# State-space scan: thirteen states by VectorE and three by GpSimd in every chunk, stepped decays two per scan, gates in other places

## The chip, the cores and the metric

One Trainium2 chip, one core. The time is that of one execution on the device in microseconds; a kernel's time is the median of its runs. Engines are named PE (TensorE), DVE (VectorE), ACT (ScalarE), POOL (GpSimd) and SP (SyncE, which only starts transfers here).

## The reference, cut to what matters

The program is a small vision tower: patch embedding and four pairs of a mixing layer and a feed-forward layer, on 32 images of 17 tokens and 256 features. The change lies in the second mixing layer, a state-space model with 512 inner channels (four chunks of 128 partitions) and 16 states per channel:

```python
x_conv = silu(conv(x_ssm) + conv_b)
delta = softplus(x_conv)
A_d = exp(delta[..., None] * -exp(A_log))      # one decay per token, channel and state
Bx = x_conv * x_conv
def step(h, inp):
    a_t, bx_t, c_t = inp
    h = a_t * h + bx_t[..., None]
    y = c_t * jnp.sum(h, axis=-1)              # the sum over 16 states
    return (h, y)
...
y = y_ssm * silu(res) + D * x_conv
return y @ W_out.T
```

For every channel and state there is a recurrence over the 17 tokens of an image; y is the sum of the 16 states, gated and projected back to 256 features.

## The kernel before, in words

Every engine has one instruction stream written out by hand, and the streams wait for each other through counting semaphores. In the scan stage a "plane" is one state of one chunk: 128 partitions by 544 tokens. There are 4 x 16 = 64 planes, made in two ways.

- **Scanned planes.** ACT writes the decays of a plane into one of two PSUM pairs of banks (`decay`, L1238; plane k waits for scan k-2). DVE runs one scan instruction over them (L1697) into a ring of eight planes (`RINGS`), waiting for `m_a` (the decay) and, from the ninth plane on, for `m_sum` (PE has summed the plane that held the slot). `SCANNED[c]` planes of chunk c go this way: 13, 13, 12, 12.
- **Stepped planes.** `STEPPED = (3, 4)` states of chunks 0, 1 (group 0) and of chunks 2, 3 (group 1). ACT writes their decays into SBUF (`decay_stepped`, L1245), one between two ordinary decays, all of them during chunks 0 and 1. POOL then steps through the 17 tokens for a whole group at once: one copy (L1043), and for each of 16 further tokens a multiply (L1045) and an add (L1046), each waiting for the one before. Group 0 waits for six stepped decays (`m_ap`) and for the squares of chunks 0 and 1 (`m_bx`); group 1 stands behind group 0 on POOL. The end of a group is `m_hp`.

PE sums planes in PSUM by a matmul with half an identity (`plane_sum`, L453 in the trace, two calls a plane that the trace shows as four instructions). `scanned_sums` waits for each scan, `stepped_sums` for POOL's group. Chunks 0 and 2 share a pair of banks, and so do 1 and 3; a chunk's first plane waits until DVE has read the pair's last sum (`m_t1`). PE's order is: scanned planes of chunks 0 and 1, stepped planes of 0 and 1, scanned planes of 2, six scanned planes of 3, the stepped planes of 2 and of 3, three more scanned planes of 3, the projections of chunks 0 and 1 (`project_out`, L647), the last three planes, the projection of chunk 2 and, when the last gate is done, of chunk 3.

DVE puts its gates between its scans. `gate_res(c)` (L1675) closes the residual's branch and frees its banks. `gate_y(c)` has three instructions: it multiplies the summed chunk by x (L1684, waiting for `m_y_ps`, or for all of `m_sum` in the last chunk), by the residual's gate (L1686), and adds D x (L1687). It runs behind the fourth and seventh scan of chunk 2 (for chunks 0 and 1), behind the tenth of chunk 3 (for chunk 2) and at the end. `tanh_res` (L1251) on ACT waits for PE's projections of the residual. Behind the stage `add_out` adds the result to the residual stream (L1517) and the normalisation and the next layer follow.

Of the kernel before, what the change touches and what calls it, by code (L numbers as in the profile page):

```python
# [33 lines left out]
ROT = 32  # L34
INNER = 4
STATE = 16
STEPPED = (3, 4)
SCANNED = [STATE - STEPPED[c // 2] for c in range(INNER)]
SCAN0 = [sum(SCANNED[:c]) for c in range(INNER + 1)]
RINGS = 8  # L40
# [75 lines left out]
def build(nc, dram, out, stop=99):  # L116
    CONST, const_np = constants()
    ctx = ExitStack()
    with ctx:
        sems = {}  # L120

        def sem(name):
            if name not in sems:
                sems[name] = ctx.enter_context(nc.semaphore(name))
            return sems[name]
# [53 lines left out]
        def carve(region, start, sizes):  # L179

            got = []
            for dims in sizes:
                n = int(np.prod(dims))
                v = region[:, start:start + n]
                if len(dims) == 2:
                    v = v.rearrange("p (a b) -> p a b", a=dims[0])
                if len(dims) == 3:
                    v = v.rearrange("p (a b c) -> p a b c", a=dims[0], b=dims[1])
                got.append(v)
                start += n  # L190
            return got, start
# [24 lines left out]

        PAIR = [2 * n * TOK for n in STEPPED]
        (cv, xc, delta, bx, sres, hs_ring, st0, st1), mend = carve(
# [70 lines left out]
        def half(a, s):  # L289
            return a[:, HALF * s:HALF * (s + 1)]  # L290
# [160 lines left out]
        def _(pe):  # L451
# [137 lines left out]
            if stop >= 3:  # L589
                norm_T("n1")  # L590
                pe.wait_ge(sem("ld_m"), 48)

                def project_in(m, b):

                    for s in range(2):
                        for c in range(KD):
                            last = mm(PS[:, b + s, 0:HALF], w_in[:, c, 128 * m:128 * m + 128], half(xT[:, c, :], s),
                                      c == 0, c == KD - 1)
                    last.then_inc(sem("m_x"), 1)

                for m in range(INNER):
                    project_in(m, 2 * m)
                pe.wait_ge(sem("m_in"), 4)
                pe.wait_ge(sem("m_taps"), 1)
                for s in range(2):
                    rows = xpad[:, INNER - 1, :].rearrange("p (b t) -> p b t", b=BATCH)[:, 16 * s:16 * s + 16, :]
                    for k in range(4):
                        last = mm(PS[:, 2 + s, 0:HALF].rearrange("p (b t) -> p b t", t=SEQ),
                                  taps[:, 128 * k:128 * k + 128], rows[:, :, k:k + SEQ], k == 0, k == 3)
                last.then_inc(sem("m_conv3"), 1)  # L610
                project_in(4, 4)
                project_in(5, 6)
                for m in (6, 7):
                    pe.wait_ge(sem("m_res"), m - 5)
                    project_in(m, 4 + 2 * (m % 2))

                def plane_sum(c, plane, n):

                    for s in range(2):
                        last = mm(PS[:, 4 + 2 * (c % 2) + s, 0:HALF], half_ident, half(plane, s), n == 0, n == STATE - 1)  # L620
                    return last

                def scanned_sums(c, planes, shift=0):

                    for n in planes:
                        k = SCAN0[c] + n
                        if n == 0 and c < 2:
                            pe.wait_ge(sem("m_res"), 3 + c)
                        if n == 0 and c >= 2:
                            pe.wait_ge(sem("m_t1"), c - 1)  # L630
                        pe.wait_ge(sem("m_hs"), k + 1)
                        plane_sum(c, hs_ring[:, k % RINGS, :], n + shift).then_inc(sem("m_sum"), 1)

                def stepped_sums(c, first):

                    g = c // 2
                    pe.wait_ge(sem("m_hp"), g + 1)
                    for n in range(STEPPED[g]):
                        last = plane_sum(c, stepped[g][:, 2 * n + c % 2, :], first + n)
                    if c < INNER - 1:  # L640
                        last.then_inc(sem("m_y_ps"), 1)

                def project_out(c, tiles):

                    for i in tiles:
                        o = PS[:N[i], 4 + i // 2, D * (i % 2):D * (i % 2) + D] if i < 4 else PS[:N[i], 0, 0:D]
                        last = nc.tensor.matmul(o, cv[:, c, T0[i]:T0[i] + N[i]], w_out[:, c, :], start=c == 0 and i % 2 == 0,  # L647
                                                stop=c == INNER - 1, skip_group_check=True)
                        if c == INNER - 1:
                            last.then_inc(sem("sum_ps"), 1)  # L650

                scanned_sums(0, range(SCANNED[0]))
                scanned_sums(1, range(SCANNED[1]))
                stepped_sums(0, SCANNED[0])
                stepped_sums(1, SCANNED[1])
                scanned_sums(2, range(SCANNED[2]))
                scanned_sums(3, range(6))
                stepped_sums(2, SCANNED[2])
                stepped_sums(3, 6)
                scanned_sums(3, range(6, 9), STEPPED[1])  # L660
                pe.wait_ge(sem("m_t1"), 3)
                pe.wait_ge(sem("m_y"), 2)
                project_out(0, range(4))
                project_out(1, range(4))
                scanned_sums(3, range(9, SCANNED[3]), STEPPED[1])
                pe.wait_ge(sem("m_y"), 3)
                project_out(2, range(4))
                for c in range(3):
                    project_out(c, [4])
                pe.wait_ge(sem("m_y"), INNER)  # L670
                project_out(3, range(TILES))
# [314 lines left out]
        def _(pool):  # L986
# [38 lines left out]
            if stop >= 3:  # L1025
# [11 lines left out]
                for g in range(2):  # L1037
                    now = lambda t: (st0, st1)[g].rearrange("p (n q t) -> p n q t", n=STEPPED[g], t=SEQ)[:, :, :, t]
                    b_t = lambda t: bc(bx_flat.rearrange("p (g q t) -> p g q t", g=2, t=SEQ)[:, g, :, t].unsqueeze(1),
# [80 lines left out]
        def _(act):  # L1120
# [81 lines left out]
            if stop >= 3:  # L1202
# [38 lines left out]
                def decay_stepped(g, z):  # L1241

                    c, n = 2 * g + z // STEPPED[g], z % STEPPED[g]
                    act.wait_ge(sem("m_delta"), c + 1)
                    A(later(stepped[g][:, 2 * n + c % 2, :]), later(delta[:, c, :]), ACT.Exp,  # L1245
                      scale=al[:, c, SCANNED[c] + n:SCANNED[c] + n + 1]).then_inc(sem("m_ap"), 1)
# [6 lines left out]
                for c in range(INNER):  # L1253
                    for n in range(SCANNED[c]):
                        decay(c, n)
                        if c == 0 and n == 1:
                            act.preload_act_table_set("exp_and_others")
                            tanh_res(0)
                            tanh_res(1)
                        if c == 0 and n in (4, 6):  # L1260
                            tanh_res(n // 2)
                        if c < 2 and 2 <= n < 2 + 2 * STEPPED[c]:
                            decay_stepped(c, n - 2)

            if stop >= 4:
                def high1(q):
# [11 lines left out]
                for C in range(C1):  # L1278
                    e, c = C // F1C, C % F1C
# [134 lines left out]
        def _(dve):  # L1414
# [117 lines left out]
            if stop >= 1:  # L1532
# [6 lines left out]
                for i in range(TILES):  # L1539
                    n = N[i]  # L1540
# [4 lines left out]
                for i in range(TILES):  # L1545
                    n = N[i]
# [8 lines left out]
            if stop >= 2:  # L1555
# [6 lines left out]
                for i in range(TILES):  # L1562
                    n, w = N[i], WIDTH[i]
# [61 lines left out]
            if stop >= 3:  # L1625
# [65 lines left out]
                for c in range(INNER):  # L1691
                    for n in range(SCANNED[c]):
                        k = SCAN0[c] + n
                        dve.wait_ge(sem("m_a"), k + 1)
                        if k >= RINGS:
                            dve.wait_ge(sem("m_sum"), k - RINGS + 1)
                        V.tensor_tensor_scan(hs_ring[:, k % RINGS, :], across(2 * (k % 2)), bx[:, c, :], 0.0,  # L1697
                                             ALU.mult, ALU.add).then_inc(sem("m_hs"), 1)
                        if c == 0 and n == 1:
                            gate_res(0)  # L1700
                            gate_res(1)
                        if c == 0 and n in (4, 6):
                            gate_res(n // 2)
                        if c == 2 and n in (3, 6):
                            gate_y(n // 3 - 1)
                        if c == 3 and n == 9:
                            gate_y(2)
                gate_y(3)
                add_out("m", [4, 4, 5, 5, 0], "n1f", 2)
# [176 lines left out]
            if stop >= 7:  # L1886
# [7 lines left out]
                for n in range(4):  # L1894
                    c = n % 2
# [186 lines left out]
```

## Time and profile before

| what | us |
|---|---|
| median of 3 runs | 878.39 (872.41, 878.77, 878.39) |
| the profiled execution | 876.2 |
| its span, first to last instruction | 874.1 |
| PE busy in it | 776.4 (89%) |
| DVE busy | 483.8 (55%) |
| ACT busy | 354.1 (41%) |
| POOL busy | 342.4 (39%) |

The span is the trace's; the execution's own time has 2.1 us around it. All times in the rows below are counted from the start of the span. The scan stage lies between about 137 us (the first scan is at 140.17) and 237 us. An engine's share over the whole span says little about this stage: what counts in it is which engine waits for which.

### The profile page before, as it was taken

How to read it: one execution, taken by the hardware profiler on the slowest of the kernel's cores; microseconds unless marked ns; L12 is line 12 of the kernel's file. 1: busy time of each engine (PE TensorE's matmuls, PEld its weight loads, DVE VectorE, ACT ScalarE, POOL GpSimd, SP SyncE). 2: the span in 40 equal slices, each digit the busy share in tenths (PEclk: the TensorE clock that was granted, in tenths of full speed). 3: DMA queues.
4: the chain of work that ended last, by engine and by line, in shares of the span. 5: the costliest groups of instructions: out<-in, count | busy, mean ns of one | idle time of the engine just before them, and what ended most of it. 6: DMA issues, size and time to landing. Idle time of an engine off the chain costs nothing.

```text
span 874.1 us, 15633 instructions
## 1 busy us (share of the span) xinstructions
PE 776.4 (89%) x6353; PEld 685.4 (78%) x6353; DVE 483.8 (55%) x940; ACT 354.1 (41%) x704; POOL 342.4 (39%) x300
## 2 busy tenths in 40 slices
PE   4889886977999999999998799879999999999457
PEld 3676655755889999999986477678999999998345
DVE  0264559977464233333356767366565756544875
ACT  0122238724146666655522144354444444423120
POOL 0430010997064444444213666263345543402430
PEclk9899997997979999999998859989999999999659
DMA  9500040000003362212041000011422232000000
GB/s 374 195 0 2 1 193 0 1 0 1 1 1 116 132 230 97 78 69 97 2 171 46 1 2 2 1 55 41 157 73 73 74 131 87 2 1 1 3 4 25
DMA packets 11702, 55.47 MB, mean 63 GB/s; under 512 B 2450, under 2 KB 3428, under 8 KB 7536
## 3 DMA queue, kind: packets, MB, share of 16 engines
q1 hardware_dynamic: 11632, 54.49, 17.0%
q8 instruction: 50, 0.82, 0.4%
q14 instruction: 20, 0.16, 0.1%
HBM read 53.90 MB, written 0.58 MB: 62 GB/s over the span
## 4 chain that ended last, share of the span: by engine, by line
PE 68%; DVE 14%; POOL 8%; ACT 4%; issue 3%; DMA 2%; SPq 1%; DVEq 0%; POOLq 0%; ACTq 0%
PE PS L453 65%; POOL bc L1046 4%; POOL bc L1045 3%; PE PS L802 1%; DMA bc<-w_tok_dram 1%; DMA ring<-ws_dram 1%; PE PS L647 1%; DVE bc L1639 1%; DVE st L1430 1%; PE PS L470 1%; DVE bc L1697 1%; DVE xn L1451 1%; DVE bc L1770 1%; POOL rstd L1000 1%; DVE h L1517 1%
## 5 line engine op out<-in xcount | busy, mean ns | idle before, releaser
L453 PE MATMUL PS<-bc_r 128*128 128x272 f32 x1568 | 308.4, 290 | 4.5 <-DVE bc_r L1509 3.0
L453 PEld LDWEIGHTS PS<-bc_r 128*128 128x128 f32 x1568 | 251.9, 189 | 5.7 <-DVE bc_r L1509 3.0
L453 PE MATMUL PS<-bc_r,ring_r 128*128 128x272 f32 x784 | 225.4, 290 | 0.0
L453 PE MATMUL PS<-bc 32*32 32x68 f32 (+12 forms) x2006 | 154.5, 324 | 45.9 <-DVE bc L1948 14.6
L453 PEld LDWEIGHTS PS<-bc 32*32 32x32 f32 (+9 forms) x2006 | 110.1, 161 | 83.4 <-issue 17.4
L453 PEld LDWEIGHTS PS<-bc_r,ring_r 128*128 128x128 f32 x784 | 148.7, 190 | 0.0
L1056 POOL TENSOR_TENSOR ring_r<-ring,bc_r 128x512 fp32r<-128x512 f32 x64 | 87.2, 1365 | 98.6 <-ACT bc_r L1271 97.6
L1090 POOL TENSOR_TENSOR ring_r<-ring,bc_r 128x768 fp32r<-128x768 f32 x44 | 83.5, 1900 | 102.6 <-ACT bc_r L1353 101.6
L1737 DVE TENSOR_TENSOR bc_r<-w_in,bc_r 128x544 fp32r<-128x544 f32 x64 | 47.3, 742 | 120.4 <-ACT bc_r L1293 120.2
L453 PE MATMUL PS<-ring_r,bc_r 128*128 128x272 f32 x512 | 100.9, 292 | 1.1 <-issue 0.6
L1000 POOL TENSOR_TENSOR rstd<-var,cst 119x3 f32<-119x3 f32 (+3 forms) x16 | 14.1, 898 | 203.8 <-DVE var L1437 176.1
L453 PEld LDWEIGHTS PS<-ring_r,bc_r 128*128 128x128 f32 x512 | 82.4, 192 | 1.7 <-issue 1.7
L1855 DVE TENSOR_TENSOR w_in<-w_in,PS 128x272 f32<-128x272 f32 x88 | 38.5, 437 | 81.3 <-ACT w_in L1377 81.1
L453 PE MATMUL PS<-bc,misc 128*128 128x272 f32 x256 | 67.6, 421 | 11.7 <-POOL bc L1046 9.6
L1292 ACT ACTIVATE w_in<-PS,w_b 128x544 f32<-128x544 f32 x64 | 45.7, 714 | 76.5 <-PE PS L453 76.5
L453 PE MATMUL PS<-ring_r 128*128 128x272 f32 x256 | 75.0, 293 | 0.0
L1862 DVE TENSOR_TENSOR bc_r<-w_in,bc_r 128x272 fp32r<-128x272 f32 x88 | 74.5, 846 | 0.1
L1377 ACT ACTIVATE w_in<-PS 128x272 f32<-128x272 f32 x88 | 34.9, 397 | 95.1 <-PE PS L453 93.4
L453 PEld LDWEIGHTS PS<-bc,misc 128*128 128x128 f32 x256 | 50.6, 202 | 28.3 <-POOL bc L1046 10.5
L1697 DVE TENSOR_TENSOR_SCAN bc<-PS,bc 128x544 f32<-128x544 f32 x50 | 59.9, 1266 | 0.5 <-ACT PS L1238 0.5
L1271 ACT ACTIVATE bc_r<-ring 128x512 fp32r<-128x512 f32 x64 | 39.8, 630 | 29.5 <-PE PS L647 24.8
L453 PEld LDWEIGHTS PS<-ring_r 128*128 128x128 f32 x256 | 49.0, 192 | 0.0
(257 smaller groups left out, 1009.0 us busy)
## 6 DMA issues: line engine op xcount, KB each, us to landing
ring<-ws_dram SPq DMA_DIRECT2D x11, 1536.0 KB, 6.6
ring<-ws_dram SPq DMA_DIRECT2D x16, 1024.0 KB, 4.9
bc<-w_cat_dram SPq DMA_DIRECT2D x1, 3080.0 KB, 16.5
bc<-weight_row SPq DMA_DIRECT2D x8, 272.0 KB, 5.5
bc<-w_o_dram SPq DMA_DIRECT2D x2, 1024.0 KB, 14.3
ring<-w_all_dram SPq DMA_DIRECT2D x8, 256.0 KB, 5.3
bc<-patches_dram SPq DMA_DIRECT2D x1, 1632.0 KB
w_in<-w_in_dram SPq DMA_DIRECT2D x1, 1024.0 KB, 5.8
```

What stands on the lines that cost most here:

```text
L453: return nc.tensor.matmul(dst, lhsT, rhs, start=start, stop=stop)
L1045: link(nc.gpsimd.tensor_tensor(now(t), now(t), now(t - 1), ALU.mult))
L1046: ins = nc.gpsimd.tensor_tensor(now(t), now(t), b_t(t), ALU.add)
L1056: nc.gpsimd.tensor_tensor(lo1[:, q % RING1, :], raw1[:, q % RING1, :], as_f32(hi1[:, q % RING1, :]), ALU.subtract).then_inc(sem("w_lo"), 1)
L1090: nc.gpsimd.tensor_tensor(lo2[:, q % RING2, :], raw2[:, q % RING2, :], as_f32(hi2[:, q % RING2, :]), ALU.subtract).then_inc(sem("w_lo"), 1)
L1271: A(hi1[:, q % RING1, :], raw1[:, q % RING1, :], ACT.Copy).then_inc(sem("w_hi"), 1)
L1292: A(halves(act_f1[:, C % 3, :]), both(b), ACT.Relu, bias=w_b1[:, e, c:c + 1])
L1377: A(sil[:, u % 3, :], PS[:, 2 * (u % 2), 0:HALF], ACT.Silu).then_inc(sem("f2_s"), 1)
L1697: V.tensor_tensor_scan(hs_ring[:, k % RINGS, :], across(2 * (k % 2)), bx[:, c, :], 0.0, ALU.mult, ALU.add).then_inc(sem("m_hs"), 1)
L1737: V.tensor_tensor(h1[:, 2 * (C % SLOTS1) + LO, :], act_f1[:, C % 3, :], as_f32(h1[:, 2 * (C % SLOTS1) + HI, :]), ALU.subtract).then_inc(se ...
L1855: V.tensor_tensor(act_f2[:, u % 3, :], sil[:, u % 3, :], PS[:, 2 * (u % 2) + 1, 0:HALF], ALU.mult).then_inc(sem("f2_g"), 1)
L1862: V.tensor_tensor(half(h2[:, 2 * (C % SLOTS2) + LO, :], s), act_f2[:, u % 3, :], as_f32(half(h2[:, 2 * (C % SLOTS2) + HI, :], s)), ALU.sub ...
```

## The change

`STEPPED` becomes `(3, 3)`: chunks 2 and 3 too have thirteen scanned and three stepped states. ACT issues two stepped decays behind each of three ordinary ones, instead of one behind each of six (or eight). On DVE the gates of chunks 0 and 1 go behind the sixth and ninth scan of chunk 2, and the gate of chunk 2 behind the ninth scan of chunk 3. On PE five instead of six scanned planes of chunk 3 stand ahead of the stepped sums, four behind them, then two between the projections of chunks 0 and 1, and two behind these.

```diff
-STEPPED = (3, 4)
+STEPPED = (3, 3)
...
                 scanned_sums(2, range(SCANNED[2]))
-                scanned_sums(3, range(6))
+                scanned_sums(3, range(5))
                 stepped_sums(2, SCANNED[2])
-                stepped_sums(3, 6)
-                scanned_sums(3, range(6, 9), STEPPED[1])
+                stepped_sums(3, 5)
+                scanned_sums(3, range(5, 9), STEPPED[1])
                 pe.wait_ge(sem("m_t1"), 3)
                 pe.wait_ge(sem("m_y"), 2)
                 project_out(0, range(4))
+                scanned_sums(3, range(9, 11), STEPPED[1])
                 project_out(1, range(4))
-                scanned_sums(3, range(9, SCANNED[3]), STEPPED[1])
+                scanned_sums(3, range(11, SCANNED[3]), STEPPED[1])
...
-                        if c < 2 and 2 <= n < 2 + 2 * STEPPED[c]:
-                            decay_stepped(c, n - 2)
+                        if c < 2 and 2 <= n < 2 + STEPPED[c]:
+                            decay_stepped(c, 2 * (n - 2))
+                            decay_stepped(c, 2 * (n - 2) + 1)
...
-                        if c == 2 and n in (3, 6):
+                        if c == 2 and n in (5, 8):
                             gate_y(n // 3 - 1)
-                        if c == 3 and n == 9:
+                        if c == 3 and n == 8:
                             gate_y(2)
```

## Rows read from the trace of the kernel before

**Rows 1.** The page: busy time, share of the span and instructions of each engine.

```profile
PE 776.4 (89%) x6353; PEld 685.4 (78%) x6353; DVE 483.8 (55%) x940; ACT 354.1 (41%) x704; POOL 342.4 (39%) x300
```

**Rows 2.** Timeline of PE: start, length, what, count, idle before and its releaser.

```profile
214.57 11.86 PE L453 MATMUL PS<-bc,misc 128*128 128x272 f32 x44 [5.77 <-POOL bc L1046]
226.27 3.62 PE L647 MATMUL PS<-w_out,bc 128*119 128x256 f32 x16
229.73 2.91 PE L453 MATMUL PS<-bc,misc 128*128 128x272 f32 x12
232.48 5.34 PE L647 MATMUL PS<-w_out,bc 128*119 128x256 f32 x24
```

**Rows 3.** Timeline of DVE behind the stage: the first residual adds.

```profile
236.56 0.76 DVE L1517 TENSOR_TENSOR h<-PS,h 119x256 f32<-119x256 f32 x2 [1.58 <-PE PS L647]
```

**Rows 4.** Timeline of POOL: both copies, two multiplies in the second group, its last add.

```profile
152.88 0.53 POOL L1043 COPY bc<-bc 128x192 f32<-128x192 f32 x1 [33.50 <-ACT bc L1245]
...
179.97 0.64 POOL L1043 COPY bc<-bc 128x256 f32<-128x256 f32 x1
...
200.47 0.75 POOL L1045 TENSOR_TENSOR bc<-bc 128x256 f32<-128x256 f32 x1
...
202.50 0.75 POOL L1045 TENSOR_TENSOR bc<-bc 128x256 f32<-128x256 f32 x1
...
213.44 1.08 POOL L1046 TENSOR_TENSOR bc<-bc 128x256 f32<-128x256 f32 x1
```

**Rows 5.** Timeline of DVE: scans, the first and the third output gate.

```profile
149.18 2.51 DVE L1697 TENSOR_TENSOR_SCAN bc<-PS,bc 128x544 f32<-128x544 f32 x2 [0.47 <-ACT PS L1238]
...
152.21 27.37 DVE L1697 TENSOR_TENSOR_SCAN bc<-PS,bc 128x544 f32<-128x544 f32 x23
184.71 0.72 DVE L1684 TENSOR_TENSOR bc<-PS,bc 128x544 f32<-128x544 f32 x1 [5.13 <-PE PS L453]
...
194.47 17.81 DVE L1697 TENSOR_TENSOR_SCAN bc<-PS,bc 128x544 f32<-128x544 f32 x15
220.06 0.72 DVE L1684 TENSOR_TENSOR bc<-PS,bc 128x544 f32<-128x544 f32 x1 [7.77 <-PE PS L453]
```

**Rows 6.** Timeline of ACT: stepped decays (L1245), an ordinary decay (L1238), a tanh.

```profile
143.37 0.72 ACT L1245 ACTIVATE bc<-bc,m_small 128x512 f32<-128x512 f32 x1
143.98 0.69 ACT L1238 ACTIVATE PS<-bc,m_small 128x512 f32<-128x512 f32 x1
...
147.33 0.62 ACT L1251 ACTIVATE bc<-PS 128x544 f32<-128x544 f32 x1 [1.44 <-PE PS L453]
147.85 0.71 ACT L1245 ACTIVATE bc<-bc,m_small 128x512 f32<-128x512 f32 x1
...
152.03 0.71 ACT L1245 ACTIVATE bc<-bc,m_small 128x512 f32<-128x512 f32 x1
```

**Rows 7.** DVE's groups, 184 to 195 us: count, busy us, mean ns, idle.

```profile
L1687 DVE SCALAR_TENSOR_TENSOR bc<-bc,m_small 128x544 f32<-128x544 f32 x2 | 3.0, 1516 | 0.1
L1686 DVE TENSOR_TENSOR bc<-bc 128x544 f32<-128x544 f32 x2 | 1.8, 884 | 0.1
```

**Rows 8.** The same groups, 219 to 236 us, where POOL is idle.

```profile
L1687 DVE SCALAR_TENSOR_TENSOR bc<-bc,m_small 128x544 f32<-128x544 f32 x2 | 1.6, 785 | 0.1
...
L1686 DVE TENSOR_TENSOR bc<-bc 128x544 f32<-128x544 f32 x2 | 1.4, 724 | 0.1
```

**Rows 9.** Windows: length, busy PE, PEld, DVE, ACT, POOL, granted clock, DMA.

```profile
193.20:195.70 2.50, 0.64 (x3) 0.19 (x1) 2.50 (x3) 0.00 (x0) 2.34 (x3) 1.00 0.00 0
197.30:200.50 3.20, 3.20 (x8) 2.35 (x8) 3.20 (x4) 1.80 (x3) 2.96 (x4) 0.50 0.00 0
...
214.60:217.60 3.00, 3.00 (x7) 2.30 (x8) 0.00 (x0) 0.00 (x0) 0.00 (x0) 0.50 0.00 0
217.80:238.00 20.20, 20.20 (x94) 16.61 (x93) 8.29 (x13) 0.14 (x1) 0.00 (x0) 1.00 0.00 1
```

**Rows 10.** Windows: the stage behind the scan.

```profile
262.00:450.00 188.00, 187.59 (x1481) 186.48 (x1481) 66.82 (x96) 108.41 (x179) 74.85 (x56) 1.00 0.27 96
```

## The prediction

> **What bounds the kernel now.** I read four views in this order. First the page: the span is 874.1 us and TensorE is busy for 89% of it [rows 1], so a saving of another engine counts only where TensorE stands still for it. The program touches the state-space scan alone, so next the timeline of TensorE in that stage: four pieces from 214.57 us hold the end of the scan [rows 2], and the first piece begins after 5.77 us of idleness that GpSimd's line 1046 ended. The residual add that hands the stage on starts at 236.56 us [rows 3].
>
> Third, GpSimd's timeline: its chain of 2 x 33 instructions begins at 152.88, released by ScalarE's last stepped decay of the first two chunks (line 1245), goes into the second group at 179.97 and ends at 213.44 + 1.08 = 214.52 [rows 4]. It has no gap between its ends: **GpSimd's chain sets when TensorE may start its last piece**. Fourth, VectorE and ScalarE. VectorE, which scans the other states, stands idle 5.13 us before the first output gate and 7.77 us before the third [rows 5], both waits for sums that wait for GpSimd. So VectorE has 12.9 us to give.
>
> After the stage TensorE is busy for 187.59 of 188 us [rows 10]: what the scan stage gains is handed on whole. No transfer, no queue of SyncE and no other stage is edited.
>
> **The change, part by part.**
>
> *Two stepped decays per scan.* ScalarE's instructions follow each other every 0.61 us (143.37 to 143.98) [rows 6]. Now a stepped decay follows each ordinary one; then two do, so the six of the first group are out after three scans instead of six. The third pair still stands behind the third tanh (line 1251), which TensorE releases at 147.33 in either order [rows 6]. Behind it come 147.33 + 0.52 = 147.85 and 148.46, where the sixth was at 152.03. GpSimd starts 3.57 us earlier, at 149.31.
>
> The price lies on VectorE. Three ScalarE instructions take 1.84 us and a scan's pitch is 1.19 (17.81/15) [rows 5], so a pair can hold back a scan by 0.66. In chunk 0 I follow it: the fourth ordinary decay moves from 143.98 to 144.59, the fifth to 146.43, the sixth to 149.07; scans three to seven wait, but 0.47 us of waiting was there already [rows 5], and the scan of 152.21 [rows 5] comes at 152.76: 0.55 late. In chunk 1 ScalarE leads by most of a scan; the three pairs cost 0.17 + 0.67 + 0.64 = 1.5, and I add 0.1 for rounding. VectorE reaches the end of chunk 1 2.15 us later; bounds are 0.6 (all absorbed) and 3.9 (six pairs at 0.66).
>
> *GpSimd steps three states of chunks 2 and 3, not four.* The second group then has the size of the first, which took 179.97 - 152.88 = 27.09 us [rows 4]. The second took 34.55; undisturbed, a step of 2.03 (200.47 to 202.50) [rows 4] gives 16 x 2.03 + 0.72 = 33.2, so 1.35 us went where VectorE's gates ran beside it. I keep that 1.35 (bounds 0 and 2.7). Its end: 149.31 + 27.09 + 27.09 + 1.35 = 204.84.
>
> *VectorE scans thirteen.* One scan more in each of chunks 2 and 3, two at 1.19. The gates move: the first behind the sixth scan of chunk 2 instead of the fourth, the second behind the ninth instead of the seventh, the third behind the ninth of chunk 3 instead of the tenth. Count from the four scans of chunk 2 that ended at 184.71 - 5.13 = 179.58 [rows 5]: now at 181.7, and the two further at 184.1. By then TensorE has the sums of the first gate (GpSimd's first group ends at 176.4, chunk 1's last plane at 178, three planes of 0.92 us each, so 180.8): **the 5.13 us wait is gone**. A gate beside GpSimd takes 0.72 + 0.88 + 1.52 us by its three lines [rows 5, 7]: 3.1 each. So 187.2; three scans, 190.7; second gate, 193.8; nine scans to the fifth of chunk 3, 204.5. Behind these gates only scans are queued, and TensorE's sums of chunk 2, which need the first gate's first instruction (bank reuse); TensorE catches up at 0.92 a plane against 1.19. The ring of eight does not hold VectorE: the gate comes before the first scan that needs its bank emptied.
>
> The Trainium skill (GPSIMD Engine Reference, 8. Key points) says that a VectorE instruction with two SBUF inputs contends with GpSimd; the trace agrees for line 1687 and half for line 1686 [rows 7, 8], and if both lines of both gates doubled as line 1687 does, the sum below would be 9.4 instead of 10.8.
>
> *TensorE's order.* The stepped sums of chunks 2 and 3 lose a plane each and the scanned ones gain it; one plane moves from before GpSimd's release to after it, so behind the release there are still 14 planes, and the eight projections between are only split differently. Nothing is added. A plane is four matmuls; 12 take 2.75 (229.73 to 232.48) and 16 of the projection 3.46 (226.27 to 229.73) [rows 2]. Before the release it needs the plane of the fifth scan of chunk 3: 204.5 + 0.92 = 205.4. GpSimd is there at 204.9, so **TensorE's last piece starts at 205.4 instead of 214.57: 9.2 us**.
>
> *The clock in that piece.* 44 matmuls took 11.70 where 44 x 2.75/12 = 10.08: 1.6 us went to the lower clock, granted 0.50 (1.2 GHz) in 214.6 to 217.6 behind the idleness, and 1.00 after [rows 2, 9]. In the new order TensorE works until 205.4 with gaps of some 0.3 us and one of 2 us near 194, so I expect full clock there: 1.6 more (bounds 0 and 1.6). The third gate finds its sums at 208.3 and VectorE free at 209.2; the four scans behind it end at 216.2, and TensorE wants the first of them at 216.3, when it ends at 212.6. This order hides gate and scans behind 14 planes; without that cover the scans would cost 1.19 each.
>
> **Sum**: 9.2 + 1.6 = 10.8 us. The profiled execution took 876.2 us (874.1 of span and 2.1 around it), so 865.4; it lies 2.2 under the median of the runs shown, 878.39, against which it is 867.6. As the three runs lie between 872.41 and 878.77 I put the forecast between these two, 866.5.
>
> **Rivals.**
>
> *A: the clock falls once on the path.* A gap of 2.5 us or so in TensorE (busy 0.64 of 193.2 to 195.7) was followed by 0.50 in 197.3 to 200.5 [rows 9], and the new order still has a gap there. Half clock makes a plane 1.8 us, over the scan's 1.19, so TensorE falls behind and arrives late, or the last piece has such a stretch. Either costs up to 1.6: gain 9.2, 867.0 to 869.2. The Trainium skill (TensorE: Matmul & The Clock Gate, Part 1: The HAM clock gate) calls the lower rate the default, lifted by activity; by that rule every gap of the new order can bring it back, and the trace agrees at 197.3 [rows 9].
>
> *B: VectorE is late.* If all six pairs cost 0.66 and the gates 3.5, it is 2.5 us later at the fifth scan of chunk 3; gain 10.8 - 2.5 = 8.3, or 6.7 with A as well: 867.9 to 871.7. GpSimd with its 1.35 doubled ends at 206.2 and lies inside that. For it: the pairs are the one new wait. Against: 12.9 us of idleness stand against 2.15 us of delay and 2.4 of added scans.
>
> *C: the earlier start does not come*, because another release of GpSimd than the sixth stepped decay counts. Then only the smaller group is saved, 34.55 - 28.44 = 6.1, with or without the clock's 1.6: 868.5 to 872.3. Against: the row of the first copy names line 1245 as its releaser [rows 4].
>
> *D, slower: the whole last piece runs at the lower clock.* 56 matmuls of sums and 30 of projections at full rate are 19.3 us; before they took 1.6 more, 20.9, and doubled they take 38.6: 17.7 lost, less 9.2 is 8.5 slower, 884.7 to 886.9. As each microsecond at half rate loses half of itself, it decides from 10.8 / 0.5 = 21.6 us at 1.2 GHz on the path, here or in the stage behind. For it: low stretches follow idleness. Against: in both read here TensorE was at work and full clock came back [rows 9].
>
> **How the numbers follow.** The forecast 0.55 (864 to 868), A 0.2, B 0.13, C 0.08, D 0.04. One per cent, 8.8 us, is about what a measurement can tell from no change; the line is at 869.6. All of the forecast but its scatter, most of A and a part of B lie below: faster 0.70. Slower by over 1% is D alone, 0.04; the rest, 0.26, lies within 1%. The range: at the bottom the lowest run less the sum, 872.41 - 10.8 = 861.6, rounded to 861; at the top B and C, 872.5. That leaves out D and the ends of the scatter.
>
> **What would show it.** GpSimd's first copy near 149.3 and its second near 176.4; its last add near 205; no wait of VectorE at line 1684 for chunks 0 to 2; scans of chunk 1 late by some 0.6 each behind three pairs; TensorE's sums running through 205 with granted clock 1.00, and the residual add near 225.8. Wrong it would be if VectorE waits for the ring (line 1696) or TensorE for a scan in the last piece, or if the clock there is 0.50.

## The result

The changed kernel takes 865.88 us in the median (863.36 to 867.49), the kernel before 877.52. The ratio is 0.987, 95% interval 0.983 to 0.990: faster by 1.3%, forecast 866.5.

In this program the stretch that counts is the scan stage: from the start of VectorE's first scan to the start of the residual add that hands the stage on. Both ends are read from the timeline of VectorE in each kernel's trace, so what happens ahead of and behind the stage drops out. In the changed kernel VectorE's lines have numbers higher by two (the scan is L1699, the gates L1686, L1688 and L1689, the residual add L1519) and GpSimd's by one (the copy is L1044, multiply and add L1046 and L1047).

| kernel | first scan | residual add | stage, us | GpSimd's first copy and its end, both after the first scan |
|---|---|---|---|---|
| before | 140.17 | 236.56 | 96.39 | 12.71, 74.35 |
| changed | 144.83 | 230.31 | 85.48 | 9.15, 64.73 |

The kernel before begins with the first of these lines and ends with [rows 3]; the changed kernel begins and ends with the other two:

```profile
140.17 2.46 DVE L1697 TENSOR_TENSOR_SCAN bc<-PS,bc 128x544 f32<-128x544 f32 x2
```

```profile
144.83 2.47 DVE L1699 TENSOR_TENSOR_SCAN bc<-PS,bc 128x544 f32<-128x544 f32 x2
...
230.31 0.76 DVE L1519 TENSOR_TENSOR h<-PS,h 119x256 f32<-119x256 f32 x2 [1.58 <-PE PS L647]
```

The stage is 10.91 us shorter, where 10.8 was the sum. The spans differ by 9.1 (874.1 and 865.0), because this execution came to its first scan 4.66 us later and was 2.8 us shorter behind the stage. The windows in which the two executions part are ahead of the stage, in code that the change does not touch. First the kernel before (length, busy PE, PEld, DVE, ACT, POOL, then TensorE's granted clock, DMA share, GB/s; a clock of 1.00 is 2.4 GHz and 0.50 is 1.2 GHz, and a value between them is the mean of a window):

```profile
75.00:90.00 15.00, 13.02 (x139) 7.31 (x138) 3.08 (x9) 4.27 (x18) 0.00 (x0) 1.00 0.01 2
```

and the changed kernel:

```profile
75.00:90.00 15.00, 13.02 (x83) 7.11 (x82) 2.22 (x8) 3.18 (x16) 0.00 (x0) 0.66 0.01 2
```

TensorE got through 83 matmuls at a clock of 0.66 where it had got through 139 at 1.00. All ten other traces, those of the kernel before with small edits among them, have 0.66 to 0.68 in this window too and reach their first scan between 144.7 and 145.3 us: the trace of the kernel before was lucky there. Behind the stage the twelve traces take 632.5 to 637.9 us, so 2.8 us there is within the scatter.

In the stage itself, TensorE's timeline in the changed kernel answers to [rows 2]:

```profile
199.47 19.80 PE L453 MATMUL PS<-bc,misc 128*128 128x272 f32 x76 [1.48 <-DVE bc L1699]
219.10 1.89 PE L647 MATMUL PS<-w_out,bc 128*119 128x256 f32 x8
220.83 2.00 PE L453 MATMUL PS<-bc,misc 128*128 128x272 f32 x8
222.66 1.89 PE L647 MATMUL PS<-w_out,bc 128*119 128x256 f32 x8
224.39 2.00 PE L453 MATMUL PS<-bc,misc 128*128 128x272 f32 x8
226.22 5.34 PE L647 MATMUL PS<-w_out,bc 128*119 128x256 f32 x24
```

The 5.77 us of idleness ahead of the stepped sums are gone: 76 matmuls run in one piece from the end of chunk 2 through the stepped sums to the first projection. GpSimd's timeline, against [rows 4]:

```profile
153.98 0.52 POOL L1044 COPY bc<-bc 128x192 f32<-128x192 f32 x1 [29.93 <-ACT bc L1246]
...
181.11 0.52 POOL L1044 COPY bc<-bc 128x192 f32<-128x192 f32 x1
...
208.68 0.88 POOL L1047 TENSOR_TENSOR bc<-bc 128x192 f32<-128x192 f32 x1
```

VectorE's timeline, against [rows 5]: three scans of chunk 1 wait for ScalarE, and the gates of chunks 0, 1 and 2 (L1686) wait for nothing.

```profile
168.48 1.29 DVE L1699 TENSOR_TENSOR_SCAN bc<-PS,bc 128x544 f32<-128x544 f32 x1 [0.29 <-ACT PS L1239]
170.32 1.29 DVE L1699 TENSOR_TENSOR_SCAN bc<-PS,bc 128x544 f32<-128x544 f32 x1 [0.55 <-ACT PS L1239]
172.16 16.64 DVE L1699 TENSOR_TENSOR_SCAN bc<-PS,bc 128x544 f32<-128x544 f32 x14 [0.55 <-ACT PS L1239]
188.72 0.70 DVE L1686 TENSOR_TENSOR bc<-PS,bc 128x544 f32<-128x544 f32 x1
...
195.03 0.69 DVE L1686 TENSOR_TENSOR bc<-PS,bc 128x544 f32<-128x544 f32 x1
...
213.51 0.69 DVE L1686 TENSOR_TENSOR bc<-PS,bc 128x544 f32<-128x544 f32 x1
...
226.42 0.72 DVE L1686 TENSOR_TENSOR bc<-PS,bc 128x544 f32<-128x544 f32 x1 [5.90 <-PE PS L453]
```

Only the last gate waits, 5.90 us for TensorE: behind GpSimd's end TensorE is now the bound. The windows, against [rows 9], first from the middle of chunk 0 to the end of the stage and then its last parts:

```profile
156.00:230.30 74.30, 70.12 (x287) 52.02 (x286) 65.16 (x59) 34.34 (x51) 48.63 (x64) 1.00 0.00 1
```

```profile
199.50:209.90 10.40, 10.31 (x36) 6.25 (x37) 10.40 (x9) 6.23 (x9) 9.12 (x13) 1.00 0.00 1
210.00:219.00 9.00, 9.00 (x41) 7.47 (x40) 8.93 (x10) 4.15 (x6) 0.00 (x0) 1.00 0.00 0
219.00:230.00 11.00, 11.00 (x52) 8.98 (x51) 3.76 (x5) 0.00 (x0) 0.00 (x0) 1.00 0.01 1
```

The granted clock is 1.00 throughout.

The chain of waits says the same from the other side. Its shares over the whole span name line 453 on PE with 72% and no GpSimd line among those given, where GpSimd's two lines had 4 and 3% before (first the kernel before, then the changed kernel; the view cuts both lines):

```profile
PE PS L453 65%; POOL bc L1046 4%; POOL bc L1045 3%; PE PS L802 1%; DMA bc<-w_tok_dram 1%; DMA ring<-ws_dram 1%; PE PS L647 1%; DVE bc L1639 1%; DVE st L1430 1%; PE PS L470 1%; DVE bc L1697 1%; DVE xn L1451 1%; DVE bc L1770 1%; POOL rstd L10
```

```profile
PE PS L453 72%; DVE bc L1699 2%; PE PS L803 1%; DMA bc<-w_tok_dram 1%; PE PS L647 1%; DVE bc L1641 1%; PE PS L470 1%; DVE xn L1453 1%; DVE bc L1772 1%; DVE bc L1922 1%; DVE st L1432 1%; DVE bc L1932 1%; ACT xT L1147 1%; DVE bc L1926 1%; DVE
```

### The profile page after: what moved, and what is told of

It is laid out like the page before. It is cut to its first block, busy times and chain, and to the rows that moved or that the text cites. A ratio compares the mean times of both kernels' runs of the same rounds, so it can differ in the third digit from the quotient of the medians.

```text
span 865.0 us, 15639 instructions
## 1 busy us (share of the span) xinstructions
PE 776.3 (90%) x6353; PEld 683.5 (79%) x6353; DVE 484.4 (56%) x942; ACT 355.0 (41%) x704; POOL 336.5 (39%) x300
## 4 chain that ended last, share of the span: by engine, by line
PE 75%; DVE 15%; ACT 4%; issue 3%; POOL 1%; DMA 1%; SPq 0%; DVEq 0%; ACTq 0%; POOLq 0%
PE PS L453 72%; DVE bc L1699 2%; PE PS L803 1%; DMA bc<-w_tok_dram 1%; PE PS L647 1%; DVE bc L1641 1%; PE PS L470 1%; DVE xn L1453 1%; DVE bc L1772 1%; DVE bc L1922 1%; DVE st L1432 1%; DVE bc L1932 1%; ACT xT L1147 1%; DVE bc L1926 1%; DVE bc L1788 1%
## 5 line engine op out<-in xcount | busy, mean ns | idle before, releaser
L453 PE MATMUL PS<-bc 32*32 32x68 f32 (+12 forms) x2006 | 155.7, 329 | 46.0 <-DVE bc L1950 14.6
L453 PE MATMUL PS<-bc,misc 128*128 128x272 f32 x256 | 64.4, 400 | 4.2 <-DVE bc L1699 3.1
L1699 DVE TENSOR_TENSOR_SCAN bc<-PS,bc 128x544 f32<-128x544 f32 x52 | 62.7, 1268 | 2.9 <-ACT PS L1239 2.9
L453 PEld LDWEIGHTS PS<-bc,misc 128*128 128x128 f32 x256 | 47.0, 190 | 21.0 <-DVE bc L1699 10.7
L1239 ACT ACTIVATE PS<-bc,m_small 128x512 f32<-128x512 f32 x52 | 35.6, 689 | 28.9 <-DVE bc L1699 28.9
```

Of the source, the lines that this page charges most:

```text
L453: return nc.tensor.matmul(dst, lhsT, rhs, start=start, stop=stop)
L1239: A(later(across(2 * (k % 2))), later(delta[:, c, :]), ACT.Exp, scale=al[:, c, n:n + 1])\
```

## The experiments

All stages, one profiled execution each; the ratios are to runs of the kernel before beside them, whose medians were 878.11, 878.61 and 878.04 us in the three rounds:

| kernel | first scan | residual add | stage, us | median, us | ratio to before, interval |
|---|---|---|---|---|---|
| pairs alone | 144.72 | 237.71 | 92.99 | 876.03 | 0.998 (0.995 to 1.001) |
| three stepped, no pairs | 144.86 | 235.22 | 90.36 | 870.72 | 0.990 (0.986 to 0.993) |
| change, old gates | 145.33 | 230.61 | 85.28 | 867.24 | 0.986 (0.983 to 0.990) |
| change, old order of sums | 144.77 | 230.36 | 85.59 | 869.06 | 0.987 (0.982 to 0.992) |
| gates alone | 144.85 | 241.10 | 96.25 | 877.38 (one run) | |
| TensorE kept busy | 144.82 | 239.66 | 94.84 | 877.89 (one run) | |
| change, pairs in chunk 0 alone | 145.17 | 230.21 | 85.04 | 865.85 | 0.986 (0.984 to 0.989) |
| two stepped states | 144.87 | 226.62 | 81.75 | 864.88 | 0.984 (0.981 to 0.987) |
| change, again | 145.01 | 230.40 | 85.39 | 866.02 | 0.988 (0.984 to 0.991) |
| two stepped states, again | 144.84 | 226.68 | 81.84 | 862.84 | 0.981 (0.978 to 0.984) |

Two kernels were traced twice and their stages repeat within 0.1 us; the other stages rest on one trace each. The medians scatter by more than most of these differences: the pairs alone, and the two kernels with one run, are not told from the kernel before by their time.

### Pairs alone

The kernel before with

```diff
-                        if c < 2 and 2 <= n < 2 + 2 * STEPPED[c]:
-                            decay_stepped(c, n - 2)
+                        if c < 2 and 2 <= n < 2 + STEPPED[c]:
+                            decay_stepped(c, 2 * (n - 2))
+                            decay_stepped(c, 2 * (n - 2) + 1)
```

> The kernel before, with the stepped decays in pairs and nothing else of the change. Measured by the stage's length, from the first scan to the first residual add: 96.4 us before, 85.5 with the whole change. Theory (GpSimd's start and its length are two separate gains): GpSimd starts 3.6 us earlier against the first scan, its second group keeps 34.5 us, TensorE still stands idle before the stepped sums and still meets the lower clock behind that; stage 92.8 us, time 3.6 us below the kernel before. Rival (the pairs cost VectorE what they give GpSimd): stage 95.5 us or more. Rival (the earlier start is worth everything): below 90.

The stage is 92.99 us, 3.4 less. GpSimd's first copy comes 8.84 us after the first scan, 3.87 earlier, and TensorE still waits for GpSimd's end and still pays for the clock behind it (timelines of GpSimd and of TensorE):

```profile
153.56 0.52 POOL L1043 COPY bc<-bc 128x192 f32<-128x192 f32 x1 [30.60 <-ACT bc L1245]
...
214.10 1.10 POOL L1046 TENSOR_TENSOR bc<-bc 128x256 f32<-128x256 f32 x1
```

```profile
215.26 12.32 PE L453 MATMUL PS<-bc,misc 128*128 128x272 f32 x44 [4.97 <-POOL bc L1046]
```

GpSimd's end is 3.87 us earlier against the first scan, and 0.46 of that is lost again in these 44 matmuls, which take 12.16 us to the next piece (227.42) instead of 11.70. So an earlier start of GpSimd goes through to the end while GpSimd is the bound; the pairs' delay of VectorE does not show.

### Three stepped states without the pairs

The change with the old loop of single stepped decays (the diff above, reversed).

> The whole change but for the pairs: one stepped decay behind each of six scans. Theory: GpSimd starts as before, 12.7 us after the first scan, and its second group is 6.1 us shorter; TensorE has summed the fifth plane of chunk 3 about 5 us before that, stands idle, and meets the lower clock, so the clock's 1.6 us are not saved: stage 90.3 us. If the clock's gain came with the smaller group alone: 88.7. Rival (VectorE's two further scans bind): stage above 92.

The stage is 90.36, 6.0 less: the smaller group, with the gates and sums in their new places, which gain nothing by themselves (below). The idleness was expected at about 5 us and is 2.12. The expectation had left out a wait: VectorE stands 3.42 us before the first gate, for sums that wait for GpSimd's first group, and its later scans, which TensorE sums next, come later by that. TensorE's clock was at 0.50 from 182.5 to 189.1 as well; how much of the wait is due to it was not separated. What came of the idleness was as expected. Timeline of VectorE, then timeline and windows of TensorE:

```profile
189.88 0.72 DVE L1685 TENSOR_TENSOR bc<-PS,bc 128x544 f32<-128x544 f32 x1 [3.42 <-PE PS L453]
```

```profile
213.07 11.11 PE L453 MATMUL PS<-bc,misc 128*128 128x272 f32 x40 [2.12 <-POOL bc L1047]
```

```profile
213.10:216.40 3.30, 3.30 (x7) 2.50 (x8) 1.33 (x2) 1.38 (x2) 0.00 (x0) 0.50 0.00 0
216.60:224.00 7.40, 7.40 (x34) 6.12 (x33) 6.13 (x7) 1.38 (x2) 0.00 (x0) 1.00 0.00 0
```

The last piece again begins with a stretch at 0.50. 3.4 and 6.0 are 9.4 of the 10.9 us; about 1.5 come only when both are there.

### The clock by itself: TensorE kept busy in the kernel before

```diff
                 scanned_sums(3, range(6))
+                for _ in range(22):
+                    mm(PS[0:ROWS, 7, 0:128], const("spread")[64:128, :], ident[64:128, :], False, False)
                 stepped_sums(2, SCANNED[2])
```

The rows of this constant are zero, so the sums do not change.

> The kernel before, with 22 matmuls of TensorE that add nothing (zeros, into chunk 3's open sum) ahead of the stepped sums of chunk 2, in the idleness of 5.77 us before GpSimd's end; they take about 4.9 us. Theory (idleness lowers the clock, and the last piece pays 1.6 us for it): granted clock 1.00 behind GpSimd's end, the 44 matmuls take 10.1 to 10.3 us instead of 11.7, stage 94.8 us. Rival (the 1.6 us are the start of a chain of sums, or the lower clock comes whatever TensorE does): stage 96.4.

The stage is 94.84 us, 1.55 less, with GpSimd's end where it was (74.31 us after the first scan). Timeline of GpSimd, then timeline and windows of TensorE:

```profile
218.06 1.07 POOL L1048 TENSOR_TENSOR bc<-bc 128x256 f32<-128x256 f32 x1
```

```profile
213.30 5.06 PE L453 MATMUL PS<-cst 64*119 64x128 f32 x44
219.19 10.35 PE L453 MATMUL PS<-bc,misc 128*128 128x272 f32 x44 [0.82 <-POOL bc L1048]
```

```profile
219.20:229.40 10.20, 10.20 (x45) 8.47 (x46) 4.61 (x5) 0.00 (x0) 0.00 (x0) 1.00 0.01 2
```

The same 44 matmuls take 10.2 us to the next piece instead of 11.7, at a clock of 1.00. Work that adds nothing shortened the stage, in the one trace taken of it: the third part of the gain is the clock that idleness had taken away. 3.40 + 6.03 + 1.55 is 10.98, and the change brought 10.91.

### The places of the gates

The change with the three old places, and the kernel before with the first two gates in the new ones (the third stays):

```diff
-                        if c == 2 and n in (5, 8):
+                        if c == 2 and n in (3, 6):
                             gate_y(n // 3 - 1)
-                        if c == 3 and n == 8:
+                        if c == 3 and n == 9:
                             gate_y(2)
```

> The whole change, with VectorE's three output gates at their old places (behind the fourth and seventh scan of chunk 2, the tenth of chunk 3). Theory (GpSimd's earlier end removed the waits, not the places): the sums of the first gate are there some 0.8 us before the fourth scan ends, no wait comes back, stage 85.5 us within 0.6. Rival (the places are what removed the 5.13 us wait): VectorE waits 1 us or more at the first gate and the stage is 86.5 to 90.

```diff
-                        if c == 2 and n in (3, 6):
+                        if c == 2 and n in (5, 8):
                             gate_y(n // 3 - 1)
```

> The kernel before, with the first two output gates behind the sixth and ninth scan of chunk 2 and nothing else of the change. Theory (GpSimd sets the stage's end): VectorE's first wait falls from 5.13 us to some 2.8, its wait before the third gate grows by as much, and the stage stays at 96.4 us within 0.5. Rival (VectorE's waits are on the path): stage 94 or less.

With the old places the changed kernel's stage is 85.28 us, against 85.48; the first gate comes without a wait behind the fourth scan of chunk 2 (timeline of VectorE):

```profile
186.81 0.70 DVE L1686 TENSOR_TENSOR bc<-PS,bc 128x544 f32<-128x544 f32 x1
```

In the kernel before the new places leave 96.25 of 96.39 us. The wait before the first gate becomes 2.73 and the one before the third 10.03:

```profile
189.35 0.72 DVE L1684 TENSOR_TENSOR bc<-PS,bc 128x544 f32<-128x544 f32 x1 [2.73 <-PE PS L453]
...
224.60 0.72 DVE L1684 TENSOR_TENSOR bc<-PS,bc 128x544 f32<-128x544 f32 x1 [10.03 <-PE PS L453]
```

In the kernel before the places only move VectorE's waiting about, and in the changed one no wait comes back: they gain nothing in either.

### TensorE's order of sums

The change with six planes of chunk 3 ahead of the stepped sums, three behind, both projections together and four planes behind those, as before.

```diff
-                scanned_sums(3, range(5))
+                scanned_sums(3, range(6))
...
-                stepped_sums(3, 5)
-                scanned_sums(3, range(5, 9), STEPPED[1])
+                stepped_sums(3, 6)
+                scanned_sums(3, range(6, 9), STEPPED[1])
...
-                scanned_sums(3, range(9, 11), STEPPED[1])
                 project_out(1, range(4))
-                scanned_sums(3, range(11, SCANNED[3]), STEPPED[1])
+                scanned_sums(3, range(9, SCANNED[3]), STEPPED[1])
```

> The whole change, with TensorE's sums of chunk 3 in their old places (six planes ahead of the stepped sums, three behind, the rest behind the projections of chunks 0 and 1). Theory: TensorE waits one scan longer (1.18 us) and has one plane less (0.92) behind it, 0.3 us longer: stage 85.8 us. Rival (the order is what keeps the clock up or hides the third gate): stage 87 or more, with idleness of TensorE before the stepped sums or the granted clock at 0.50 behind it.

85.59 us, 0.11 longer: the order gives nothing that can be measured.

### Who arrives last now: pairs in chunk 0 alone, and two stepped states

The change with pairs in chunk 0 and single stepped decays in chunk 1:

```diff
-                        if c < 2 and 2 <= n < 2 + STEPPED[c]:
+                        if c == 0 and 2 <= n < 2 + STEPPED[c]:
                             decay_stepped(c, 2 * (n - 2))
                             decay_stepped(c, 2 * (n - 2) + 1)
+                        if c == 1 and 2 <= n < 2 + 2 * STEPPED[c]:
+                            decay_stepped(c, n - 2)
```

> The whole change, with pairs in chunk 0 alone and single stepped decays in chunk 1, which GpSimd needs only when its second group starts. Theory (VectorE and GpSimd arrive together): VectorE is 1.4 us earlier from chunk 1 on, GpSimd ends where it did, TensorE's last piece starts 0.4 us earlier: stage 85.1 us. Rival (VectorE's delay alone is on the path): stage 84.1. Rival (GpSimd alone): 85.5.

85.04 us, 0.44 less. VectorE was 1.8 us earlier from chunk 2 on, and TensorE then stood waiting for GpSimd:

```profile
209.74 9.43 PE L453 MATMUL PS<-bc,misc 128*128 128x272 f32 x40 [1.14 <-POOL bc L1047]
```

TensorE had come to the end of its earlier sums at 208.60, 63.43 us after the first scan, and GpSimd ended at 64.51. In the changed kernel GpSimd ends at 64.73 and TensorE begins its last 40 matmuls at about 65.1: both arrived together there, within half a microsecond.

The next kernel takes this one and gives GpSimd less; the third gate and the stepped sums move forward with it:

```diff
-STEPPED = (3, 3)
+STEPPED = (3, 2)
...
-                scanned_sums(3, range(5))
+                scanned_sums(3, range(1))
                 stepped_sums(2, SCANNED[2])
-                stepped_sums(3, 5)
-                scanned_sums(3, range(5, 9), STEPPED[1])
+                stepped_sums(3, 1)
+                scanned_sums(3, range(1, 6), STEPPED[1])
...
-                scanned_sums(3, range(9, 11), STEPPED[1])
+                scanned_sums(3, range(6, 10), STEPPED[1])
                 project_out(1, range(4))
-                scanned_sums(3, range(11, SCANNED[3]), STEPPED[1])
+                scanned_sums(3, range(10, SCANNED[3]), STEPPED[1])
...
-                        if c == 3 and n == 8:
+                        if c == 3 and n == 4:
                             gate_y(2)
```

> The kernel of e7 with two stepped states in chunks 2 and 3 and fourteen scanned, the third gate behind the fifth scan of chunk 3, and TensorE's stepped sums behind the first plane of chunk 3. Theory (after the change TensorE's backlog of 14 planes behind GpSimd's end is the bound, and VectorE stands 5.9 us before its last gate): GpSimd ends 6 us earlier, TensorE takes the four stepped planes while VectorE still scans, VectorE's last wait shrinks below 3 us; stage 83.2 us, 2.3 below the whole change. Rival (VectorE's two further scans are on the path, 1.18 us each): stage 86.5 or more.

81.75 us. GpSimd ends 58.47 us after the first scan, 6.3 earlier than in the changed kernel; TensorE hardly waits for it any more (its weight loads 0.5 us in all), and VectorE's only wait for TensorE's sums is 2.92 (timelines of GpSimd and of VectorE):

```profile
202.68 0.66 POOL L1047 TENSOR_TENSOR bc<-bc 128x128 f32<-128x128 f32 x1
```

```profile
186.95 0.69 DVE L1688 TENSOR_TENSOR bc<-PS,bc 128x544 f32<-128x544 f32 x1
187.67 0.72 DVE L1690 TENSOR_TENSOR bc<-bc 128x544 f32<-128x544 f32 x1
188.43 0.87 DVE L1691 SCALAR_TENSOR_TENSOR bc<-bc,m_small 128x544 f32<-128x544 f32 x1
...
222.73 0.72 DVE L1688 TENSOR_TENSOR bc<-PS,bc 128x544 f32<-128x544 f32 x1 [2.92 <-PE PS L453]
```

It is 1.45 us better than expected. The first two gates took 2.3 us each here (the first from 186.95 to the next scan at 189.23), where the changed kernel's took 2.7 and 3.1; whether that is where the 1.45 us come from was not tested. To know whether the time follows the stage, both kernels ran once more side by side:

> The changed kernel once more, to stand beside the kernel with two stepped states on the same chip. Every theory expects a stage of 85.5 us and a ratio to the kernel before near 0.987; a ratio beyond 0.983 to 0.990 would say that the first interval was too narrow.

> The kernel with two stepped states in chunks 2 and 3 once more, beside the changed kernel. Its stage was 81.75 us, 3.7 under the changed kernel's. Theory (the stage after it runs on unchanged): 3.7 us below the changed kernel in time as well, ratio to the kernel before near 0.983. Rival (what the stage gains is given back behind it): the two kernels within 1.5 us of each other.

The stages repeat, 85.39 and 81.84. The medians are 866.02 and 862.84, 3.2 us apart for 3.6 in the stage, with ratios to the kernel before of 0.988 (0.984 to 0.991) and 0.981 (0.978 to 0.984): the intervals just meet, but side by side every run of the version with two stepped states (859.21 to 863.60) lies below every run of the changed kernel (864.50 to 869.95). It is the fastest of those run.

## Why the prediction was right, step by step

- **GpSimd sets when TensorE may start.** Shown: shortening its chain alone, by an earlier start or by a smaller group, shortened the stage by 3.4 and 6.0 us, and moving two of VectorE's gates alone by 0.1.
- **The earlier start**, 3.57: GpSimd's first copy came 9.15 us after the first scan instead of 12.71, 3.56. Rival C is out.
- **The price on VectorE**, 2.15 by the end of chunk 1: the first scan of chunk 2 came 36.80 us after the first scan of all, before 34.61: 2.19. The three waits in chunk 1 are 0.29 + 0.55 + 0.55 us. Rival B is out: it has VectorE 2.5 us behind the forecast at the fifth scan of chunk 3, and that scan ended 64.0 us after the first, where the forecast had 64.3. But 0.44 us of the price did lie on the path, as the kernel with pairs in chunk 0 alone shows.
- **The smaller group**, 27.09 + 1.35 = 28.44: it took 64.73 - 36.28 = 28.45. The disturbance by the gates stayed, but it is spread over their lines in another way: in the groups of VectorE from 188 to 199 us the mean of L1688 is 1084 ns and of L1689 1153, where the same two instructions had 884 and 1516 before [rows 7]:

```profile
L1689 DVE SCALAR_TENSOR_TENSOR bc<-bc,m_small 128x544 f32<-128x544 f32 x2 | 2.3, 1153 | 0.1
L1688 DVE TENSOR_TENSOR bc<-bc 128x544 f32<-128x544 f32 x2 | 2.2, 1084 | 0.1
```

Against [rows 8], where GpSimd is idle (724 and 785), both are longer by about a half, and neither doubled. The Trainium skill (GPSIMD Engine Reference, 8. Key points) names VectorE instructions with two SBUF inputs as ones that contend with GpSimd, and the trace agrees by these figures. The sum of 9.4, for both lines doubling, was not what came; it was reckoned too low as well, as [rows 7, 8] give about 0.5 us a gate for it, so 9.8.

- **The gates.** The prediction counted the 5.13 us wait as gone together with the gates' new places. With the old places it is gone as well, so the places did not remove it; in gates alone, without GpSimd's earlier start, 2.73 us of it stay. The sum did not depend on it, since it followed VectorE to the fifth scan of chunk 3 either way.
- **The last piece**, from 205.4 on the old clock, 65.2 us after the first scan: 40 matmuls at 2.75/12 us ahead of 219.10 begin at 209.9, which is 65.1.
- **The clock**, 1.6: 1.55 by the kernel that changed nothing else. Rivals A and D are out in these executions: in both traces of the changed kernel, and in the five traces of variants that keep the pairs at least in chunk 0, TensorE's clock was 1.00 from 10 us after the first scan to the end of the stage. Why no fall came is not shown. The gap that rival A feared was 1.48 us here, before 199.47; but with the old gates it was 2.01 us and no fall followed it either, while 1.97 us in the kernel before was followed by 0.50 [rows 9]. So full clock was a right guess here rather than something the rows of before could tell. The two gaps in TensorE's timeline, first the kernel before, then the change with the old gates and its windows:

```profile
195.80 13.00 PE L453 MATMUL PS<-bc,misc 128*128 128x272 f32 x44 [1.97 <-DVE bc L1697]
```

```profile
197.33 22.23 PE L453 MATMUL PS<-bc,misc 128*128 128x272 f32 x84 [2.01 <-DVE bc L1699]
```

```profile
195.30:197.30 2.00, 0.02 (x1) 0.00 (x0) 2.00 (x3) 0.00 (x0) 1.84 (x3) 1.00 0.00 0
197.40:219.50 22.10, 22.01 (x85) 15.18 (x86) 22.03 (x21) 11.74 (x17) 11.51 (x16) 1.00 0.00 1
```

- **From the stage to the time.** 10.91 us in the stage; the medians differ by 11.6, with an interval of the ratio that reaches from 8.8 to 14.6 us of 877.52. Faster by over 1% had a chance of 0.70; the upper end of the interval is that one per cent. That the forecast of 866.5 came within 0.6 us of the median is in part luck: four runs of the changed kernel lie 4.1 us apart, and the forecast was put between two bases 2.2 us apart.

## What to carry to other kernels

When one engine's chain releases another's last piece, price the chain's start, its length and the state in which it leaves the waiting engine as three gains; here they were 3.4, 6.0 and 1.5 us and added up to the whole within 0.1. Two engines that share a job are balanced when both arrive together at the one that joins them, and then the joining engine's backlog is the next bound: moving another two planes from GpSimd to VectorE, though VectorE looked full, took a further 3.6 us together with single stepped decays in chunk 1 (0.44 of it by themselves). TensorE then took its stepped sums with hardly a wait for GpSimd and had less left to do behind VectorE's last scan; the third gate and the order of sums moved too, and their shares were not separated. Moving the gates or the sums without shortening GpSimd's chain was worth 0.1 to 0.2 us here, in either direction.

## What had not been expected of the hardware

The same untouched code ahead of the stage took 4.66 us more or less between two executions, and 0.66 against 1.00 of granted clock in one window of 15 us goes with it; this is over two fifths of what the change brings, so a stage read between two events of its own told kernels apart where medians of a few runs did not. GpSimd's steps of 128 elements took 513 and 699 ns a multiply and an add, of 192 elements 614 and 887, in the groups of GpSimd of the kernel with two stepped states, so a state less does not save its whole share:

```profile
L1047 POOL TENSOR_TENSOR bc<-bc 128x192 f32<-128x192 f32 x16 | 14.2, 887 | 1.3
L1047 POOL TENSOR_TENSOR bc<-bc 128x128 f32<-128x128 f32 x16 | 11.2, 699 | 1.3
L1046 POOL TENSOR_TENSOR bc<-bc 128x192 f32<-128x192 f32 x16 | 9.8, 614 | 1.3
L1046 POOL TENSOR_TENSOR bc<-bc 128x128 f32<-128x128 f32 x16 | 8.2, 513 | 1.3
```

Beside these shorter steps VectorE's gates were hardly disturbed: 0.72 and 0.87 us on L1690 and L1691 of that kernel, where the same instructions took 1.08 and 1.15 on average beside steps of 192 elements in the changed kernel. What makes the difference was not followed up.
